# Tokens of finished stages turned where they lie, and four steps of the second attention moved

### What does this kernel compute?

```python
x = L0_attn_x                                    # (16, 256, 128), float32
x = _layernorm(x + _L0_attn_ref(x, ...))         # rotary causal attention, 16 heads of 8
x = _layernorm(x + _L0_ffn_ref(x, ...))          # one of 8 experts, 128 x 128, + x once more
x = _layernorm(x + _L1_attn_ref(x, ...))         # window of 65 keys, and 25 global keys
x = _layernorm(x + _L1_ffn_ref(x, ...))          # two of 8 experts, 128 -> 512 -> 128

# in _L1_attn_ref
a_loc = softmax(where(valid, Q . Kw * scale, NEG_INF));  local = a_loc . Vw
a_g = softmax(Q . Kg * scale);                           glob = a_g . Vg
out = (0.7 * local + 0.3 * glob) @ Wo.T + bo
```

### What was edited?

- The tokens of both middle stages are turned directly from `x_b` and `x_a`, by TensorE's wait for the normalised tiles (`x_out`); the DMA copies and the buffer `xf` are gone.
- The split weights are staged in `xs`, in part of `later` and in `parts_sb`, in place of the key and query buffers. Waits for their stores come before the first later use of those buffers.
- In the second attention the turn of the finished heads (`round_ont`) and its copy move one unit later; for j of 2 and 3 ScalarE copies the maxima (`keep_mx`) ahead of the exponential of unit 3; VectorE's `residual` comes directly behind its maxima of (2, 2).
- The loop over the mixture's groups is written out, with no loop instruction, on all engines.

```diff
--- before.py
+++ after.py
@@ -57,8 +57,9 @@
         def s(what):
             return sem(f"{name}_{what}")
 
-        self.x_base, self.q_base = (8 * B, 16 * B) if earlier else (0, 0)
-        self.x_in = earlier.x_in if earlier else [s("x_in0"), s("x_in1")]
+        self.q_base = 16 * B if earlier else 0
+        if not earlier:
+            self.x_in = [s("x_in0"), s("x_in1")]
         self.xt_done, self.xt_kept = s("xt_done"), s("xt_kept")
         self.pj_done, self.pj_kept = s("pj_done"), s("pj_kept")
         self.sum_done = s("sum_done")
@@ -257,9 +258,13 @@
         def round_xt(batch, par):
             if not (isinstance(batch, int) and batch == 0):
                 bank_read("xt", i, p, th)
-            pe.wait_ge(L.x_in[par], L.x_base + 8 * (batch - par) + 16)
+            if L.local:
+                pe.wait_ge(T.mixed, 2 * batch + 2)
+            else:
+                pe.wait_ge(L.x_in[par], 8 * (batch - par) + 16)
             for tau in range(2):
-                m = turn(T.mi[0][:, tau * P:(tau + 1) * P], T.xin[:, par, tau, :])
+                m = turn(T.mi[0][:, tau * P:(tau + 1) * P],
+                         W.resid[:, 2 * batch + tau, :] if L.local else T.xin[:, par, tau, :])
             m.then_inc(L.xt_done, 1)
 
         def round_vg():
@@ -456,7 +461,7 @@
                     round_pj(j)
                 if j == 0 and u == 1 and th.finish:
                     round_ot()
-                if j == 1 and u == (1 if L.local else 0) and th.finish:
+                if j == 1 and u == (2 if L.local else 0) and th.finish:
                     round_ont()
                 if j == 2 and u == 1 and L.local and th.scores:
                     round_vg()
@@ -542,6 +547,8 @@
             else:
                 for q_in in L.q_in:
                     wait(act, q_in, L.q_base + 16 * (i + 1))
+                if L.local and i == 1 and tau == 0:
+                    act.wait_ge(T.parts_out[2], 8 * GROUPS)
                 qf = T.qf[(i + 1) % 3 if L.local else 0]
                 act.copy(qf[:, :, tau * P:(tau + 1) * P], from_).then_inc(L.q_kept, 1)
 
@@ -587,9 +594,11 @@
                     keep_rt()
                 if j == 3 and u == 2 and th.prep:
                     keep_stack(1, 1)
+                if L.local and u == 3 and j > 1 and th.max_step(j):
+                    keep_mx(j)
                 if th.pass2_unit(L.local, j, u):
                     exp(j, u)
-                if j == 1 and u == 0 and th.finish:
+                if j == 1 and u == (1 if L.local else 0) and th.finish:
                     keep_ot()
                 if j == 0 and u == 2 and L.local and th.pair and p == 1:
                     second_exponential()
@@ -597,7 +606,7 @@
                     keep_stack(1, 0)
                 if j == 3 and u == 0 and th.turn_x:
                     keep_xt(i + 2)
-                if u == L.units - 1 and th.max_step(j):
+                if u == L.units - 1 and th.max_step(j) and not (L.local and j > 1):
                     keep_mx(j)
             if j < 2 and th.prep:
                 split_hi(j)
@@ -827,6 +836,8 @@
             for u in range(L.units):
                 if th.scores:
                     maxima(j, u)
+                if j == 2 and u == (2 if L.local else 0) and th.finish:
+                    residual()
                 if second_half:
                     if (j, u) == (0, 0):
                         chosen(1, 10)
@@ -853,8 +864,6 @@
                     normalise(0)
                 if j == 0 and u == 3 and th.finish:
                     normalise(1)
-                if j == 2 and u == (2 if L.local else 0) and th.finish:
-                    residual()
                 if j == 1 and u == 2 and L.local and th.scores:
                     lay_out_kg()
                 if j == 2 and u == 1 and L.local and th.scores:
@@ -966,6 +975,7 @@
 
         def token_numbers():
             q = ring_of(i)
+            pool.wait_ge(L.xs_in, 16 * (i - 2))
             wait(pool, L.sent[q], sent_before(i))
             pool.tensor_copy(T.xs[q][:, :, :, C_GOAL].bitcast(I32), T.tok[:, :, 2 * (i - 4):2 * (i - 2)]).then_inc(L.id_done, 1)
 
@@ -1027,17 +1037,21 @@
         def load(batch, par):
             sp.dma_start(T.xin[:, par, :, :], W.x_batch(batch)).then_inc(L.x_in[par], 16)
 
-        if isinstance(i, int) and i == -1:
+        if L.local:
+            pass
+        elif isinstance(i, int) and i == -1:
             load(0, 0)
             load(1, 1)
-            if behind_first is not None:
-                behind_first()
+            behind_first()
         elif th.turn_x:
             sp.wait_ge(L.xt_done, i + 1)
             load(i + 2, p)
         def gather_pair():
 
             sp.wait_ge(L.x_out, 2 * (i - 2))
+            if i == 4:
+                for stored in T.parts_out:
+                    sp.wait_ge(stored, 8 * GROUPS)
             wait(sp, L.sent[ring_of(i)], sent_before(i))
             for choice in range(2):
                 sp.dma_start(T.xs[ring_of(i)][:, choice, :, 0:D],
@@ -1090,7 +1104,6 @@
         def s(what):
             return sem(f"{name}_{what}")
 
-        self.xf_in = [s("xf_in0"), s("xf_in1")]
         self.ft_done, self.ft_kept = s("ft_done"), s("ft_kept")
         self.gate_done = s("gate_done")
         self.route = s("route")
@@ -1108,33 +1121,24 @@
         self.hi_done, self.lo_done, self.spare_in = s("hi_done"), s("lo_done"), s("spare_in")
 
 
-def groups(eng, prologue, body, epilogue):
+def groups(prologue, body, epilogue):
 
     prologue()
-    for g in range(2):
-        body(g, g)
-    with eng.Fori(2, GROUPS - 3, 2) as g:
-        body(g, 0)
-        body(g + 1, 1)
-    for g in range(GROUPS - 2, GROUPS):
+    for g in range(GROUPS):
         body(g, g % 2)
     epilogue()
 
 
 def has_next(g):
-    return not isinstance(g, int) or g + 1 < GROUPS
+    return g + 1 < GROUPS
 
 
 def has_last(g):
-    return not isinstance(g, int) or g > 0
-
-
-def mixture_sp(sp, M, T, x_from, W):
-
-
-    def load(g, p):
-        wait(sp, M.ft_done, g - 1)
-        sp.dma_start(T.xf[p][:, :, :], x_from[:, bass.ds(G4 * g, G4), :]).then_inc(M.xf_in[p], 16)
+    return g > 0
+
+
+def mixture_sp(sp, M, T, W):
+
 
     def load_weights(g, p, h):
         wait(sp, M.lo_done, 2 * (g - 2) + h + 1)
@@ -1147,15 +1151,12 @@
                      W.parts[2 * p + h].bitcast(F32)).then_inc(M.w_out[2 * p + h], 16)
 
     def prologue():
-        load(0, 0)
         for g in range(2):
             for h in range(2):
                 load_weights(g, g, h)
         sp.dma_start(W.x_rows[E * REGION:XR_ROWS, :], W.pads[E * BLOCK:(E + SPARE) * BLOCK, :]).then_inc(M.spare_in, 16)
 
     def body(g, p):
-        if has_next(g):
-            load(g + 1, 1 - p)
         if has_last(g):
             for h in range(2):
                 store_weights(g - 1, 1 - p, h)
@@ -1167,15 +1168,15 @@
         for h in range(2):
             store_weights(GROUPS - 1, (GROUPS - 1) % 2, h)
 
-    groups(sp, prologue, body, epilogue)
-
-
-def turn_tokens(pe, M, T, g, p):
-    pe.wait_ge(M.xf_in[p], 8 * (g - p) + 16)
+    groups(prologue, body, epilogue)
+
+
+def turn_tokens(pe, M, T, g, x_from, x_done):
+    pe.wait_ge(x_done, G4 * (g + 1))
     wait(pe, M.ft_kept, g)
     wait(pe, M.r_done, g - 2)
     for a in range(G4):
-        m = pe.transpose(T.mi[0][:, a * P:(a + 1) * P], T.xf[p][:, a, :], T.ident[:])
+        m = pe.transpose(T.mi[0][:, a * P:(a + 1) * P], x_from[:, G4 * g + a, :], T.ident[:])
     m.then_inc(M.ft_done, 1)
 
 
@@ -1213,10 +1214,10 @@
 
 def turn_back(pe, M, T, g, turned):
 
-    if isinstance(g, int) and g == GROUPS - 1:
+    if g == GROUPS - 1:
         pe.wait_ge(M.r_done, g)
     else:
-        pe.wait_ge(M.ft_kept, min(g + 3, GROUPS) if isinstance(g, int) else g + 3)
+        pe.wait_ge(M.ft_kept, min(g + 3, GROUPS))
     for a in range(G4):
         m = pe.transpose(T.mi[0][:, a * P:(a + 1) * P], turned[:, a * P:(a + 1) * P], T.ident[:])
     m.then_inc(M.back_done, 1)
@@ -1287,12 +1288,12 @@
     dve.tensor_tensor(chosen, T.rank[:, :, :], spread(T.top[:, 0, :], E), ALU.is_equal).then_inc(M.route, 1)
 
 
-def one_expert_pe(pe, M, T, W):
+def one_expert_pe(pe, M, T, W, x_from, x_done):
 
 
     def prepare(g, p, part):
         if part == 0:
-            turn_tokens(pe, M, T, g, p)
+            turn_tokens(pe, M, T, g, x_from, x_done)
         elif part == 1:
             gate(pe, M, T, g, p, W.gate[:])
         else:
...
@@ -1841,7 +1842,6 @@
         kidx, gi, gif = sb("kidx", [P, 2]), sb("gi", [P, NG], mybir.dt.int32), sb("gif", [P, NG])
         x_a, x_b = sb("x_a", [P, NT, D]), sb("x_b", [P, NT, D])
 
-        T.xf = [sb("xf", [P, G4, D]).ap(), T.xin.ap().rearrange("p a b d -> p (a b) d")]
         T.xt4 = [sb(f"xt4_{i}", [P, GT]) for i in range(2)]
         T.sum, T.st4, T.mv4 = sb("sum", [P, G4, D]), sb("st4", [P, G4, 6]), sb("mv4", [P, G4, 2])
         T.ve4, T.rs4, T.shift4 = sb("ve4", [P, G4]), sb("rs4", [P, G4]), sb("shift4", [P, G4])
@@ -1869,11 +1869,14 @@
 
```

(22 more changed lines are left out.)

### What did one profiled run look like?

The page is one execution under the profiler, slowest core; times in us unless marked ns, Lnnn a source line. Parts: engine busy times, 40 slices in busy tenths (PEclk is TensorE's granted clock), DMA queues, the critical chain, the costliest instruction groups (busy, mean ns, idle before and its releaser), DMA issues.

```text
span 1086.7 us, 26843 instructions
## 1 busy us (share of the span) xinstructions
PE 927.2 (85%) x7176; PEld 705.4 (65%) x7176; DVE 770.8 (71%) x3535; ACT 579.1 (53%) x1234; POOL 667.5 (61%) x1396
## 2 busy tenths in 40 slices
PE   3999999999958997699999999999998419999940
PEld 2677777777734553577777777777776318788830
DVE  3888888888825877367777877777773328888845
ACT  2566676666632342355555555555644107777724
POOL 4566666666640323166768888888876623776665
PEclk9999999999978999599999999999986559999975
DMA  6121111111023342121112121221211176777727
GB/s 186 30 51 34 43 44 32 45 31 45 23 92 124 136 167 104 35 51 37 52 31 59 44 74 49 69 61 43 57 38 34 47 224 224 248 238 236 236 64 207
DMA packets 72651, 99.07 MB, mean 91 GB/s; under 512 B 13944, under 2 KB 44792, under 8 KB 72384
## 3 DMA queue, kind: packets, MB, share of 16 engines
q1 hardware_dynamic: 62320, 84.10, 26.3%
q0 software_dynamic: 4992, 10.30, 2.7%
q10 hardware_dynamic: 5232, 3.42, 1.2%
HBM read 49.22 MB, written 24.77 MB: 68 GB/s over the span
## 4 chain that ended last, share of the span: by engine, by line
PE 73%; DVE 10%; issue 6%; DMA 3%; ACT 3%; SPq 3%; POOL 1%; DVEq 0%; ACTq 0%; POOLq 0%
PE bank L372 6%; PE bank L187 5%; PE bank L432 4%; PE bank L404 4%; PE bank L381 4%; PE bank L183 4%; PE bank L1554 4%; PE bank L1556 4%; PE bank L1555 4%; PE bank L1320 4%; PE bank L275 3%; PE bank L251 3%; PE bank L439 3%; PE bank L376 3%; PE bank L413 3%
## 5 line engine op out<-in xcount | busy, mean ns | idle before, releaser
L562 ACT ACTIVATE p<-bank 128x512 f32<-128x512 f32 (+2 forms) x384 | 215.6, 566 | 190.9 <-PE bank L404 102.0
L712 DVE CUSTOM_DVE_ANT_0 bank<-bank,band 128x160 f32<-128x160 f32 x512 | 156.0, 345 | 82.7 <-PE bank L372 75.3
L712 DVE CUSTOM_DVE_ANT_0 bank<-bank,causal 128x128 f32<-128x128 f32 (+1 forms) x512 | 169.4, 386 | 54.0 <-PE bank L376 39.8
L944 POOL TENSOR_SCALAR_AFFINE_SELECT p<-p 128x380 f32<-128x380 f32 (+1 forms) x256 | 149.1, 611 | 59.0 <-ACT p L562 57.1
L1732 POOL DMA_INDIRECT y_rows<-p,later x92 | 100.6, 1093 | 70.3 <-DVE p L1685 48.9
L712 DVE DVE_READ_ACCUMULATOR2_ANT nm<- 128x1 f32 x1024 | 143.0, 140 | 0.1
L925 POOL TENSOR_SCALAR_AFFINE_SELECT p<-p 128x256 f32<-128x256 f32 (+1 forms) x192 | 90.7, 484 | 67.0 <-ACT p L562 63.4
L372 PE MATMUL bank<-ks,qs 128*128 128x186 f32 x512 | 117.2, 313 | 2.4 <-DVE nm L720 2.1
L404 PE MATMUL bank<-qs,ks 128*128 128x160 f32 x512 | 102.9, 305 | 0.0
L372 PEld LDWEIGHTS bank<-ks,qs 128*128 128x128 f32 x512 | 81.1, 199 | 28.2 <-issue 18.8
L1625 ACT ACTIVATE p<-bank,wb 128x512 f32<-128x512 f32 x92 | 63.6, 692 | 36.9 <-PE bank L1556 21.0
(11 more groups left out here) (215 smaller groups left out, 2316.3 us busy)
## 6 DMA issues: line engine op xcount, KB each, us to landing
qs<-parts SPq DMA_DIRECT2D x46, 512.0 KB
qs<-qf SPq DMA_DIRECT2D x88, 128.0 KB, 2.4
later<-xr SPq DMA_DIRECT2D x23, 260.0 KB
qs<-later SPq DMA_DIRECT2D x40, 128.0 KB, 3.4
parts<-ks SPq DMA_DIRECT2D x8, 512.0 KB
xs<-x_b SPq DMA_DIRECT2D x16, 256.0 KB, 3.0
p<-in_w SPq DMA_DIRECT2D x12, 256.0 KB
xin<-in_x SPq DMA_DIRECT2D x16, 128.0 KB
```

The lines of the kernel that those rows point to most:

```text
L562: act.activation(pb[:, :, :].rearrange("p u c -> p (u c)")[:, lo:lo + cols], bank[:, 0:cols], ACT.Exp, scale=SCALE).then_inc(L.exp_done, 1)
L712: return dve.tensor_tensor_reduce(at, at, mask, -1.0, -BIG, ALU.add, ALU.min, nm[:, item:item + 1])
L944: pool.affine_select(out=at, in_=at, compare_op=ALU.is_ge, fill=0.0, base=base, pattern=[[0, 4], [sign, hi - lo]], channel_multiplier=-sig ...
```

### How long did it take before?

| what | value |
|---|---|
| median of three runs | 1089.44 us |
| profiled execution | 1088.42 us, span 1086.7 us |
| TensorE (PE) busy | 927.2 us, 85% of the span |
| VectorE (DVE), ScalarE (ACT), GpSimd (POOL) busy | 771, 579, 667 us |
| chain of waits, share by engine | PE 73%, DVE 10%, issue 6%, DMA 3%, ACT 3% |
| second attention, 480 to 800 us: PE, POOL, DVE, ACT busy | 303.35, 257.92, 244.34, 187.22 of 320 us |
| first mixture, 344 to 414 us: PE busy | 13.0 of every 14 us |
| last residual of the first attention (DVE, r_done) | begins at 316.41 us, takes 0.43 us |
| first turn of tokens of the first mixture | at 322.1 us |
| granted PE clock, 316 to 332 us and 432 to 452 us | 0.50 (full is 1.00) |
| last turn back of the first mixture (PE, L1221) | begins at 429.44 us, takes 0.67 us |

### Faster or slower?

New time over old: 0.9922, so faster.

Over the executions that count for it, the changed kernel takes 0.9922 of the time of the kernel before (95% interval 0.9895 to 0.995): of a median of 1091.97 us (20 runs) that is 8.5 us less, with bounds of 5.5 and 11.5. Its time spreads more than before, from 1078.51 to 1103.58 us in 20 runs with a median of 1093.95 us, against 1085.35 to 1097.70 us. The ratio leaves out the long executions, ten of the changed kernel's 20 (their mean granted clock was 0.898 to 0.906, that of the other ten, with a median of 1083.63 us, 0.910 to 0.926). The profile of the changed kernel (1098.19 us, span 1096.4 us) is of a long one, with falls of the clock in mid-stage, so it is used here for stretches at full clock, and the falls are read in experiments.

The account below looks back on a forecast made before the run. TensorE was taken to bound the middle stages, busy 303 of 320 us in the second attention. Terms 5.3 + 2.8 + 8 = 16 us took 1089.4 to about 1073.5 us; forecast 1074, 8 times in 10 between 1066 and 1082.

Parts of the forecast that it names:

- Start of the mixture: Change from first attention to mixture: first turn follows the last residual, ending 316.84 us, instead of starting at 322.1; 5.3 us saved.
- Mixture to second attention: Second stage change: ScalarE copies tokens behind its last normalising, so the projection starts about 436.9 us, not 439.66; 2.8 us saved.
- Written-out groups: Mixture's unrolled groups: nothing gained, since TensorE is busy 13 of every 14 us there.
- Second attention: Inside the second attention: removed TensorE waits give 9 us in 13.6 iterations, about 10.7 us in 16; 8 us counted.
- The 7.1 us of wait for VectorE's sum of heads: Second attention, 13.6 iterations: the turn of heads waited 7.1 us for VectorE; one unit later this is covered.
- The 3.0 us for the copy of maxima: Second attention, 13.6 iterations: the stack's turn waited 3.0 us for the copy of maxima; two thirds counted as saved.
- The way to the other side: Second attention: later heads' turn delays maxima's turn and output projection, 1.2 us in each of 16 iterations; about 1100 us.

### Why the prediction missed

Forecast were 1074 us, between 1066 and 1082, which is 16 us less than before. Measured were 8.5 us less by the ratio, about 1083.5 us of 1091.97 us, and a median of all 20 runs, 1093.95 us, that did not fall. The direction was right by the ratio; half of the gain is missing. The forecast also counted from 1089.4 us, the median of three runs, which over 20 runs is 1091.97 us. The main cause of what was measured: the stage changes, with the groups between them, gave 7.3 us, and the moves in the second attention, which were to give 8 us, gave nothing in an undisturbed iteration and made long executions common, in which TensorE's clock fell in mid-stage as far as traces were taken. With all moves put back the kernel took 1082.94 us and none of 12 runs was over 1088 us; with them in it took 1093.95 us and 12 of 20 were.

- *Start of the mixture, 5.3 us by removing the wait for the first token copy.* Measured 3.0 us (17.71 us from the last residual to the second copied group, then 14.74). "What remains in front of the turn is the last residual" was true of the turn, which came 0.1 us after the residual's end. The step that failed is "so 5.3 us go": ScalarE's copy of the turned tokens waited for GpSimd, which was clearing tiles, and began 4.4 us after the residual's end, some 3 us after the turn was done. In the kernel before this clearing ended at 321.2 us, ahead of the first turn at 322.1 us, so the slower DMA hid it. With the clearing moved ahead of the first attention the stretch took 11.62 us, 3.1 us less than in the changed kernel and 6.1 us less than before, so the 5.3 us were there to be had.
- *Mixture to second attention, 2.8 us.* Measured 3.0 us (from the mixture's last turn back to the first projection 10.22, then 7.21). Right, with its reason: ScalarE's last normalising stays on the path and only the DMA goes.
- *Written-out groups: nothing.* The stretch of the groups took 95.32 us with the loop and the token copies and 94.04 us without, and 93.66 to 94.46 us in all other kernels without. It is a small gain of 0.9 to 1.7 us that was not counted; which of the two brought it was not separated.
- *Second attention, 8 us, since TensorE is "busy 303 of 320 us, so a wait of its own that goes is time saved".* This is the step that failed most. The 7.1 us of wait for VectorE's sum of heads became 10.1 us of wait for the projection's values, which VectorE writes 0.9 us later and which the next work in the same bank needs: from the sum of heads to that work it took 1.74 us with the turn of heads in between and 1.75 us without. VectorE's order set the pace of that stretch, and the wait was its sign on TensorE; where the turn stands in it makes no difference. The 3.0 us for the copy of maxima became 2.0 us for the logits, since the residual's statistics (1.2 us) were put in front of them. Two iterations at full clock took 47.9 us before, 48.2 us with the moves, and 47.65 us when only the residual went back. So the earlier copy of maxima by itself is worth about 0.25 us in two iterations, by an estimate from these figures some 2 us in the stage, which is near what was counted for it; the moved residual took it away.
- *What nobody priced: the clock.* With the moves alone in the kernel before, the granted clock fell to 0.50 in mid-stage and that iteration took 33.35 us in place of about 24.5. The median went to 1097.05 us, against 1091.69 us of the kernel before beside it, and three of 12 runs over 1112 us. With the heads put back one of 10 runs was over 1090 us. On another chip, with the residual put back none of 7 was over 1087 us, and with the heads alone moved one of 5 was over 1090 us. These few runs suggest that long falls are common only where the later heads and the later logits come together; that no kernel with all moves ran on the other chip leaves this unproven. Why the clock falls after some of these pauses and not after others of the same length stays open.
- *A gain that nobody counted either.* In the last iterations, where work thins out, the clock falls in every kernel. From VectorE's 13th sum of heads to the last residual the kernel before took 74.92 us and the one with all moves put back 74.90 us, but the changed kernel took 70.22 us, and every other kernel with some of the moves 68.39 to 70.23 us. The fall costs less there, in two ways. With the heads turned later it begins later, about 30 us behind the 13th copy of the turned heads in the kernel with only the residual put back, against 24 us in the kernel before. With the heads back and the other two moved it begins at the same place, but the clock is at 1.00 again some 7 us later, where in the kernel before it stays at 0.50 for about 30 us. This goes with the best runs of the changed kernel (1078.51 us) being near the best of the one without moves (1077.53 us) in spite of slower iterations.
- *The way to the other side* was named as work of TensorE held up behind ScalarE's exponentials, 1.2 us in each iteration. The new waits for ScalarE, for its copies of the queries, came to 1.4 us in all of 320 us; what came instead was the clock.

The Trainium skill, page "TensorE: Matmul & The Clock Gate", section "A second HAM failure mode: psum-queue depth-cycling", tells of a kernel in which frequent very short idles between groups of matmuls, made by cycling through PSUM banks, let the clock swing between its half and its full rate. The kernel with the moves alone is like it, with 0.9 us its longest wait in the second attention and its clock going from 1.00 to 0.50; but the kernel with only the residual put back had the same 0.9 us waits and, in its one profile, held 1.00 from 480 to 768 us, so waits of that length do not by themselves make the clock fall here.

### What carries over to other kernels?

A wait on the busiest engine is worth its length only if what comes next in that engine's order, and in that bank, is ready earlier as well: follow the engine that releases it one instruction further and see when it releases the next. When a copy is taken off a path, look at all that its reader waits for, also the small start-up work that was hidden behind it. And moves that save nothing in an iteration can still change how often TensorE's clock falls: here all three together made about half of the executions some 15 us longer, which no single time would have shown. Run such a change many times and look at the spread.

### What did the runs show of the hardware?

The granted clock fell to 0.50 in the middle of a stage in which TensorE was busy 94% of the time (301.16 of 320 us in the changed kernel, 301.97 us with the moves alone), without a wait of 1 us. It then stayed at 0.50 for more than 22 us (604 to 626 us in the kernel with the moves alone) while TensorE was busy 2.00 of every 2 us, and in another place came back within 4 us (546 to 550 us in the kernel with the heads put back). One long fall cost about 9 us there, an iteration of 33.35 us among neighbours of 24.0 to 24.8 us, and 7 to 8 us in the changed kernel, with two iterations of 31.69 and 31.84 us among neighbours of 23.5 to 24.7 us.
